# A bottleneck block on 8 cores: all of x held on chip, one image of r and s, depthwise stage by chunk

## The chip, the cores and the metric

The kernel runs on the 8 cores of one Trainium2 chip. Each core computes 4 of the 32 images, and no core exchanges data with another. The metric is device time in microseconds (us) of the slowest core. A profile is one execution, recorded on the slowest core; its span runs from that core's first to its last instruction. Engines: PE is TensorE (matmuls), DVE is VectorE, ACT is ScalarE, POOL is GpSimd, and SP is SyncE, which here only issues transfers (DMAs).

## The reference

For x of 32 x 56 x 56 x 512 in fp32, with 8 groups:

```
h = group_conv1x1(x, w1, b1)            # 512 -> 128 channels
h = relu(bn(h, bn1))
h = channel_shuffle(h, 8)
h = bn(bn(depthwise3x3(h, dw_w, dw_b), bn2), bn3)
h = bn(group_conv1x1(h, w2, b2), bn4)   # 128 -> 512 channels
return relu(x + h)
```

## The kernel before

**Tiling.** A core's 4 images are cut into 18 chunks of rows, all 56 pixels wide. Image 0 has chunks 0 and 1 of 7 rows (392 pixels) and chunks 2 to 4 of 14 rows (784 pixels); images 1 and 2 have four chunks of 14 rows each (5 to 8 and 9 to 12); image 3 has chunks 13 to 15 of 14 rows, and 16 and 17 of 7. So there are 14 full and 4 half chunks. A full chunk of x is 128 partitions (channels) x 3136 fp32 (four blocks of 128 channels, KC = 4, times 784 pixels), 1568 KB.

**Stages.** SP loads a chunk of x. PE's first convolution (`conv1`, L493) writes it to PSUM, and ACT's `relu_r` (L347) scales, biases and clips it to `r_sb`. The depthwise 3x3 stage works on `s_sb`: the centre tap (`centre`) writes s from r, on ACT (L357) or DVE (L430); eight more taps (L442, all on DVE) add shifted rows of r. Four "early" taps need no row of the next chunk, four "late" ones do. Then, for each of the four blocks of output channels, ACT's `seed` (L367) puts x plus bias into a pair of PSUM banks, PE's `conv2` (L505) adds the second convolution, and ACT's `relu_x` (L373) writes the result over x in `x_sb`. SP stores it from there. Constants are prepared in the first microseconds by DVE, ACT, POOL and PE.

**Groups.** In images 1 and 2 the depthwise stage takes two chunks at a time (GROUPING), so that chunks 5 to 12 form 4 groups; all other groups are one chunk. There are 14 groups. DVE runs in steps: step g interleaves the four late taps of group g-1 with the four early taps of group g, with the centre tap behind the first late one where it is DVE's. `conv2` of a chunk waits for all late taps of its whole group.

**Order of the work.** PE and ACT follow one list, `TURNS`. Turn `r c` is conv1 and relu_r of chunk c; turn `x c.k` is conv2 and relu_x of block k of chunk c. `LEADS[c]` says how many chunks ahead of the x turns `r c` stands, R_BEFORE before which block. Four pairs of PSUM banks go round over the turns, and ACT seeds two turns ahead.

**Buffers.** `x_sb` holds 14 full chunks' worth, so chunks 0 to 14 have places of their own and chunks 15, 16 and 17 are loaded over the results of the first chunks, when these are stored. `r_sb` holds two images, `s_sb` a ring of 4 groups. So r of images 2 and 3 waits for the taps of the image two before, and the centre tap of group g for conv2 of group g-4.

**SP's queue.** Loads of chunks 0 to 14, each waiting for the landing of the third load before it (OUTSTANDING = 3); stores of chunks 0 to 3; loads of chunks 15 to 17; stores of chunks 4 to 17. A store waits for relu_x and for the landing of the third store before it. Chunks 9 to 14 are stored in two halves of 784 KB each.

Of the kernel before, what the change touches and what calls it, by code (L numbers as in the profile page):

```python
# [23 lines left out]
MAX_N = FULL_ROWS * W  # L24
# [4 lines left out]

GROUPING = [[1, 1, 1, 1, 1]] + [[2, 2]] * (CORE_IMAGES - 2) + [[1, 1, 1, 1, 1]]  # L30
# [9 lines left out]
GROUP_CHUNKS = spans(sum(GROUPING, []))  # L40
N_CHUNKS, N_GROUPS = len(CHUNKS), len(GROUP_CHUNKS)
# [38 lines left out]
def placed():  # L80

    at, pos = [], 0
    for c in range(N_CHUNKS):
        if pos + KC * pixels(c) > X_SPACE:
            pos = 0
        at.append(pos)
        pos += KC * pixels(c)
    return at


PLACE = placed()
RESIDENT = next(c for c in range(1, N_CHUNKS) if PLACE[c] == 0)


def displaced(c):

    lo, hi = PLACE[c], PLACE[c] + KC * pixels(c)
    return [b for b in range(RESIDENT) if PLACE[b] < hi and lo < PLACE[b] + KC * pixels(b)] if c >= RESIDENT else []


def chunks_of(g):
    return range(*GROUP_CHUNKS[g])


def group_of(c):
    return next(g for g in range(N_GROUPS) if c in chunks_of(g))


def group_rows(g):

    first, last = CHUNKS[chunks_of(g)[0]], CHUNKS[chunks_of(g)[-1]]
    return first[0], first[1], last[2]


def ends_image(g):
    return group_rows(g)[2] == H


def last_group_of(image):
    return max(g for g in range(N_GROUPS) if group_rows(g)[0] == image)  # L120


def centres_until(g, by_act):

    return len([k for k in range(g + 1) if (k in CENTRES_BY_ACT) == by_act])

# [29 lines left out]
def build(nc, x, consts, out):  # L156
    ctx = ExitStack()
    with ctx:
# [13 lines left out]
        only_early = x_sb[:, PLACE[RESIDENT - 1]:PLACE[RESIDENT - 1] + KC * pixels(RESIDENT - 1)]  # L172
# [4 lines left out]
        zeros = s_sb[0:1, S_RING - 1, 0:C // 2].bitcast(BF16)  # L177
# [40 lines left out]
        def on_chip(c, lo=0, hi=KC):  # L218
            return x_sb[:, PLACE[c] + lo * pixels(c):PLACE[c] + hi * pixels(c)]
# [19 lines left out]
        def r_rows(image, lo, hi):  # L239
            return r_sb[:, image % R_RING, lo * W:hi * W]  # L240

        def s_of_group(g):
            return s_sb[:, g % S_RING, 0:sum(map(pixels, chunks_of(g)))]

        def s_of(c, lo, hi):

            at = first_pixel(c) - first_pixel(chunks_of(group_of(c))[0])
            return s_of_group(group_of(c))[:, at + lo:at + hi]
# [5 lines left out]
        @block.sync  # L254
        def _(sp):
            def load(c):
                for b in displaced(c):
                    sp.wait_ge(stored[b], 16 * len(store_parts(b)))
                sp.dma_start(on_chip(c), dram(x, c)).then_inc(loaded[c], 16)  # L259

            def store(c):
                for lo, hi in store_parts(c):
                    sp.wait_ge(out_ready, c * KC + hi)
                    sp.dma_start(dram(out, c, lo, hi), on_chip(c, lo, hi)).then_inc(stored[c], 16)

            sp.dma_start(const_sb[:, :], consts).then_inc(consts_in, 16)  # L266
            for c in range(RESIDENT):
                if c >= OUTSTANDING:
                    sp.wait_ge(loaded[c - OUTSTANDING], 16)
                if c == RESIDENT - 1:  # L270
                    sp.wait_ge(w2_ready, 1)
                load(c)
            for c in range(N_CHUNKS):
                if STORES_FIRST <= c < STORES_FIRST + OUTSTANDING:
                    sp.wait_ge(loaded[RESIDENT + c - STORES_FIRST], 16)
                elif c >= OUTSTANDING:
                    sp.wait_ge(stored[c - OUTSTANDING], 16 * len(store_parts(c - OUTSTANDING)))
                store(c)
                if c == STORES_FIRST - 1:
                    for late in range(RESIDENT, N_CHUNKS):  # L280
                        load(late)
            for c in range(N_CHUNKS):
                sp.wait_ge(stored[c], 16 * len(store_parts(c)))
# [48 lines left out]
        def _(act):  # L332
# [7 lines left out]
            def relu_r(t, c):  # L340
                image, lo, hi = CHUNKS[c]
                if c == 0:
                    act.wait_ge(bn1_ready, 1)
                if image >= R_RING:
                    act.wait_ge(tapped_late, N_LATE * (last_group_of(image - R_RING) + 1))
                act.wait_ge(c1_done, c + 1)
                nc.scalar.activation(by_bank(r_rows(image, lo, hi)), pair(t), ACT.Relu, bias=bias1,  # L347
                                     scale=scale1).then_inc(r_ready, 1)

            def centre(g):  # L350
                if g == 0:
# [4 lines left out]
                act.wait_ge(r_ready, GROUP_CHUNKS[g][1])  # L356
                nc.scalar.activation(s_of_group(g), r_rows(*group_rows(g)), ACT.Identity, bias=beta,  # L357
                                     scale=tap_column(0, 0)).then_inc(centred_act, 1)
# [16 lines left out]
            for t, (kind, n) in enumerate(TURNS):  # L375
                ahead = TURNS[t + SEEDS_AHEAD] if t + SEEDS_AHEAD < len(TURNS) else ("", 0)
                if ahead[0] == "x":
                    seed(t + SEEDS_AHEAD, ahead[1])
                if kind == "r":
                    relu_r(t, n)  # L380
                elif kind == "x":
                    relu_x(t, n)
                else:
                    copy_w2(t)
                for g in CENTRES_BY_ACT:
                    if t == centre_turn(g):
                        centre(g)

        @block.vector
        def _(dve):  # L390
# [35 lines left out]
            def centre(g):  # L426
                if g >= S_RING:
                    dve.wait_ge(c2_done, KC * GROUP_CHUNKS[g - S_RING][1])
                dve.wait_ge(r_ready, GROUP_CHUNKS[g][1])
                nc.vector.tensor_scalar(s_of_group(g), r_rows(*group_rows(g)), tap_column(0, 0), beta, ALU.mult,  # L430
                                        ALU.add).then_inc(centred_dve, 1)

            def tap(g, dr, dc, done):

                image, first, end = group_rows(g)
# [5 lines left out]
                dst = rows(s_sb[:, g % S_RING, (lo - first) * W:(hi - first) * W], -dc)  # L441
                nc.vector.scalar_tensor_tensor(dst, rows(r_rows(image, lo + dr, hi + dr), dc), tap_column(dr, dc), dst,  # L442
                                               ALU.mult, ALU.add).then_inc(done, 1)

            def early(g, k):
                if k == 0:
                    dve.wait_ge(r_ready, GROUP_CHUNKS[g][1])
                    by_act = g in CENTRES_BY_ACT
                    dve.wait_ge(centred_act if by_act else centred_dve, centres_until(g, by_act))  # L449
                else:  # L450
                    dve.wait_ge(tapped_early, N_EARLY * g + k)
                tap(g, *EARLY_TAPS[k], tapped_early)

            def late(g, k):
                if k == 0:
                    dve.wait_ge(tapped_early, N_EARLY * (g + 1))
                    dve.wait_ge(r_ready, GROUP_CHUNKS[g][1] + (not ends_image(g)))
                else:
                    dve.wait_ge(tapped_late, N_LATE * g + k)
                tap(g, *LATE_TAPS[k], tapped_late)  # L460
# [3 lines left out]
            for step in range(N_GROUPS + 1):  # L464

                for k in range(max(N_EARLY, N_LATE)):
                    if step >= 1 and k < N_LATE:
                        late(step - 1, k)
                    if k == 0 and step < N_GROUPS:
                        if step not in CENTRES_BY_ACT:  # L470
                            centre(step)
                    if step < N_GROUPS and k < N_EARLY:
# [3 lines left out]
        def _(pe):  # L476
# [20 lines left out]
            def conv2(t, u):  # L497
# [3 lines left out]
                if k == 0:  # L501
                    pe.wait_ge(tapped_late, N_LATE * (group_of(c) + 1))
                pe.wait_ge(seeded, u + 1)
                for h in range(pixels(c) // HALF):
                    last = nc.tensor.matmul(bank(t, h), w2_sb[:, k * P:(k + 1) * P], s_of(c, h * HALF, (h + 1) * HALF),  # L505
# [67 lines left out]
```

## Time and profile before

| | |
|---|---|
| time, median of 3 runs | 161.55 us (160.97 to 161.58) |
| the profiled execution's own time | 160.73 us |
| its span, slowest core (core 2) | 159.0 us; the other cores 156.5 to 157.9 us |
| busy | DVE 126.1, ACT 126.6, PE 128.7 us |
| DMA | 51.5 MB, the 16 engines taken for 96.0% of the span |
| HBM read, written | 25.81 MB, 25.69 MB |

Busy shares are averages over the span. The row of tenths shows where they lie: DMA reads 8 or 9 in each slice of 4 us after the first one until the very end, while DVE and ACT are full only from about 40 us on, DVE until about 138 us and ACT until about 148 us.

### The profile page before, as it was taken

What the parts mean: (1) busy time and instruction counts of PE and PEld (TensorE: products, weight loads), DVE (VectorE), ACT (ScalarE), POOL (GpSimd) and SP (SyncE); (2) the same over time, 40 slices, a digit from 0 to 9 for tenths busy, and PEclk for the clock granted to TensorE, in tenths of its full rate; (3) what the DMA queues carried; (4) which work ended last, traced back from release to release, by engine and by line L of the source; (5) the groups of instructions that cost most, each with busy time, mean ns of one, the idle gap of its engine ahead of it and who ended that gap; (6) DMA issues with size and microseconds to landing.
All of it is one profiled execution on the core that took longest, in us unless ns stands there. A gap on an engine that the chain in (4) does not pass through costs nothing.

```text
span 159.0 us, 1650 instructions; the slowest of 8 cores (156.5 to 159.0 us)
## 1 busy us (share of the span) xinstructions
PE 128.7 (81%) x528; PEld 55.4 (35%) x528; DVE 126.1 (79%) x136; ACT 126.6 (80%) x172; POOL 7.8 (5%) x30
## 2 busy tenths in 40 slices
PE   6261987899899795799999949999999999989100
PEld 2000432234344241454453525544443444433000
DVE  1419589999999999999999999999999999700000
ACT  3033299989999999199999994999999999999200
POOL 4382000000000000000000000000000000000000
PEclk9999999999999999599999996999999999999855
DMA  5899999999999999999999999999999999999981
GB/s 90 238 323 325 341 322 325 353 353 325 334 355 331 338 339 341 347 336 426 361 211 246 334 276 420 401 360 347 344 344 335 350 350 350 349 357 369 330 347 54
DMA packets 6199, 51.59 MB, mean 324 GB/s; under 512 B 688, under 2 KB 816, under 8 KB 3376
## 3 DMA queue, kind: packets, MB, share of 16 engines
q1 hardware_dynamic: 6192, 51.50, 96.0%
q8 instruction: 4, 0.07, 0.2%
q14 instruction: 3, 0.02, 0.1%
HBM read 25.81 MB, written 25.69 MB: 324 GB/s over the span
## 4 chain that ended last, share of the span: by engine, by line
DVE 38%; ACT 22%; issue 15%; DMA 9%; PE 8%; SPq 1%; DVEq 0%; ACTq 0%
DVE s_sb L442 36%; ACT ps L367 12%; DMA x_sb<-x 9%; ACT x_sb L373 8%; PE ps L505 6%; PE ps L493 2%; ACT r_sb L347 2%; DVE s_sb L430 1%; ACT s_sb L357 1%; SPq L259 1%; SPq L266 0%; DVEq L449 0%; ACTq L366 0%
## 5 line engine op out<-in xcount | busy, mean ns | idle before, releaser
L442 DVE SCALAR_TENSOR_TENSOR s_sb<-r_sb,const_sb,s_sb 128x770 f32<-128x770 f32 (+11 forms) x112 | 118.9, 1123 | 8.8 <-ACT s_sb L357 5.4
L505 PE MATMUL ps<-s_sb,w_sb 128*128 128x392 f32 x256 | 97.7, 524 | 9.0 <-DVE s_sb L442 4.7
L505 PEld LDWEIGHTS ps<-s_sb,w_sb 128*128 128x128 f32 x256 | 46.2, 195 | 61.0 <-ACT ps L367 20.7
L367 ACT ACTIVATE ps<-x_sb,work_sb 128x784 f32<-128x784 f32 (+1 forms) x72 | 65.7, 912 | 0.0
L373 ACT ACTIVATE x_sb<-ps 128x784 f32<-128x784 f32 (+1 forms) x72 | 57.0, 813 | 5.9 <-PE ps L505 5.9
L493 PE MATMUL ps<-x_sb,const_sb 128*32 128x392 f32 x256 | 27.4, 544 | 8.7 <-DMA x_sb<-x 8.7
L347 ACT ACTIVATE r_sb<-ps,work_sb 128x784 f32<-128x784 f32 (+1 forms) x18 | 17.4, 966 | 13.6 <-PE ps L493 13.6
L493 PEld LDWEIGHTS ps<-x_sb,const_sb 128*32 128x32 f32 x256 | 6.8, 114 | 26.4 <-issue 16.6
L357 ACT ACTIVATE s_sb<-r_sb,work_sb,const_sb 128x784 f32<-128x784 f32 (+2 forms) x7 | 8.0, 1139 | 0.2
L430 DVE TENSOR_SCALAR s_sb<-r_sb,const_sb,work_sb 128x784 f32<-128x784 f32 (+2 forms) x7 | 5.2, 742 | 0.0
L512 PE MATMUL ps<-s_sb 1*128 1x512 bf16 x8 | 3.6, 626 | 1.4 <-POOL s_sb L298 1.4
L403 DVE TENSOR_SCALAR sq_in<-const_sb 128x7 f32<-128x7 f32 x1 | 0.2, 171 | 3.0 <-DMA const_sb<-consts 3.0
L326 POOL TENSOR_SCALAR x_sb<-x_sb,work_sb 128x128 f32<-128x128 f32 x4 | 2.4, 618 | 0.1
L512 PEld LDWEIGHTS ps<-s_sb 1*128 1x128 bf16 x8 | 1.0, 135 | 3.0 <-issue 1.7
L483 PEld LDWEIGHTS ps<-x_sb 128*128 128x128 f32 x8 | 1.5, 283 | 1.3 <-issue 1.3
L334 ACT ACT_TABLE_LOAD x1 | 1.3, 1283 | 0.8 <-PEq L559 0.8
L483 PE MATMUL ps<-x_sb 128*128 128x128 f32 x8 | 1.7, 377 | 0.0
L323 POOL COPY x_sb<-const_sb 64x16 f32<-64x16 f32 x8 | 1.6, 194 | 0.5
L334 ACT ACTIVATE sq_out<-sq_in 128x7 f32<-128x7 f32 x1 | 0.2, 208 | 1.2 <-DVE sq_in L403 1.2
L338 ACT COPY w_sb<-ps 128x512 f32<-128x512 f32 x1 | 0.6, 575 | 0.0
L298 POOL MEMSET s_sb<- 1x512 bf16 x1 | 0.5, 514 | 0.3 <-POOLq L559 0.3
L329 POOL TENSOR_TENSOR work_sb<-work_sb,const_sb 128x4 f32<-128x4 f32 x1 | 0.5, 522 | 0.1
(28 smaller groups left out, 6.0 us busy)
## 6 DMA issues: line engine op xcount, KB each, us to landing
x_sb<-x SPq DMA_DIRECT2D x14, 1568.0 KB, 14.6
out<-x_sb SPq DMA_DIRECT2D x16, 784.0 KB, 12.2
out<-x_sb SPq DMA_DIRECT2D x8, 1568.0 KB, 13.5
x_sb<-x SPq DMA_DIRECT2D x4, 784.0 KB, 10.9
const_sb<-consts SPq DMA_DIRECT2D x1, 117.5 KB, 2.2
```

The source lines that it names most:

```text
L323: nc.gpsimd.tensor_copy(dst[:, :, at:at + 2], w2_dense[half, k]).then_inc(tables, 1)
L326: nc.gpsimd.tensor_scalar(diagonal[:, k], ident, scale4[:, k:k + 1], None, ALU.mult)\
L347: nc.scalar.activation(by_bank(r_rows(image, lo, hi)), pair(t), ACT.Relu, bias=bias1, scale=scale1).then_inc(r_ready, 1)
L357: nc.scalar.activation(s_of_group(g), r_rows(*group_rows(g)), ACT.Identity, bias=beta, scale=tap_column(0, 0)).then_inc(centred_act, 1)
L367: nc.scalar.activation(pair(t), by_bank(on_chip(c, k, k + 1)), ACT.Identity, bias=bias4[:, k:k + 1]).then_inc(seeded, 1)
L373: nc.scalar.activation(by_bank(on_chip(c, k, k + 1)), pair(t), ACT.Relu).then_inc(out_ready, 1)
L430: nc.vector.tensor_scalar(s_of_group(g), r_rows(*group_rows(g)), tap_column(0, 0), beta, ALU.mult, ALU.add).then_inc(centred_dve, 1)
L442: nc.vector.scalar_tensor_tensor(dst, rows(r_rows(image, lo + dr, hi + dr), dc), tap_column(dr, dc), dst, ALU.mult, ALU.add).then_inc(done, 1)
L483: last = nc.tensor.matmul(ps[:, 2 * (t % PAIRS), k * P:(k + 1) * P], w2_wide[:, k * P:(k + 1) * P], diagonal[:, k], start=(k == 0), stop=T ...
L493: last = nc.tensor.matmul(bank(t, h)[2 * MID * k:2 * MID * (k + 1)], w1_sb[:, k], x_sb[:, at:at + HALF], start=True, stop=True)
L505: last = nc.tensor.matmul(bank(t, h), w2_sb[:, k * P:(k + 1) * P], s_of(c, h * HALF, (h + 1) * HALF), start=False, stop=True, skip_group_c ...
L512: nc.tensor.matmul(ps[:, b], zeros[0:1, 0:P], zeros[:, :], start=True, stop=True).then_inc(banks_open, 1)
```

## The change

All of x gets a place of its own in `x_sb` (`place(c)` = 4 x the chunk's first pixel). SP then issues all 18 loads and after them the 18 stores; stores 0 to 3 wait for the landing of loads 14 to 17. `r_sb` and `s_sb` shrink to one image each. Groups are gone: centre, early and late taps and conv2's wait go chunk by chunk, 18 chunks. An r row is now overwritten by the next image's, so that relu_r of chunk c waits for late taps of the image before (`late_taps_below`: the first late tap of the chunk below the same rows), and its centre tap for conv2 of the image before at the same rows. LEADS, R_BEFORE and CENTRES_BY_ACT have other values: ACT does 11 centre taps, DVE 7 (chunks 0, 7, 10, 11, 14, 15, 17), where before ACT did those of 7 groups and DVE those of the other 7.

```
-X_SPACE = 14 * FULL_ROWS * W * KC
-S_RING = 4
-R_RING = 2
-GROUPING = [[1, 1, 1, 1, 1]] + [[2, 2]] * (CORE_IMAGES - 2) + [[1, 1, 1, 1, 1]]
-STORES_FIRST = 4
-LEADS = [3] * 6 + [4] * 2 + [5] * 2 + [6] * 5 + [4, 3, 3]
-R_BEFORE = [0, 1]
-CENTRES_BY_ACT = range(7)
+LEADS = [9, 5, 4, 3, 3, 4, 4, 4, 5, 4, 4, 5, 4, 4, 4, 4, 4, 4]
+R_BEFORE = [1, 3]
+CENTRES_BY_ACT = [1, 2, 3, 4, 5, 6, 8, 9, 12, 13, 16]
...
+def place(c):
+    return KC * first_pixel(c)
+def rows_used_by(c):
+    image, lo, hi = CHUNKS[c]
+    return [b for b in range(N_CHUNKS) if CHUNKS[b][0] == image - 1 and CHUNKS[b][1] < hi]
+def late_taps_below(c):
+    image, lo, hi = CHUNKS[c]
+    under = [b for b in range(N_CHUNKS) if CHUNKS[b][0] == image - 1 and CHUNKS[b][1] == hi]
+    return N_LATE * under[0] + 1 if under else N_LATE * (rows_used_by(c)[-1] + 1)
...
-        x_sb = sb("x_sb", [P, X_SPACE])
-        r_sb = sb("r_sb", [P, R_RING, H * W])
-        s_sb = sb("s_sb", [P, S_RING, max(map(len, map(chunks_of, range(N_GROUPS)))) * MAX_N])
+        x_sb = sb("x_sb", [P, CORE_IMAGES * H * W * KC])
+        r_sb = sb("r_sb", [P, H * W])
+        s_sb = sb("s_sb", [P, H * W])
...
-            for c in range(RESIDENT):
+            for c in range(N_CHUNKS):
                 if c >= OUTSTANDING:
                     sp.wait_ge(loaded[c - OUTSTANDING], 16)
...
             for c in range(N_CHUNKS):
-                if STORES_FIRST <= c < STORES_FIRST + OUTSTANDING:
-                    sp.wait_ge(loaded[RESIDENT + c - STORES_FIRST], 16)
-                elif c >= OUTSTANDING:
+                if c <= OUTSTANDING:
+                    sp.wait_ge(loaded[N_CHUNKS - 1 - OUTSTANDING + c], 16)
+                else:
                     sp.wait_ge(stored[c - OUTSTANDING], 16 * len(store_parts(c - OUTSTANDING)))
                 store(c)
-                if c == STORES_FIRST - 1:
-                    for late in range(RESIDENT, N_CHUNKS):
-                        load(late)
...
             def relu_r(t, c):
-                if image >= R_RING:
-                    act.wait_ge(tapped_late, N_LATE * (last_group_of(image - R_RING) + 1))
+                if image:
+                    act.wait_ge(tapped_late, late_taps_below(c))
...
-            def centre(g):
+            def centre(c):
-                if g >= S_RING:
-                    act.wait_ge(c2_done, KC * GROUP_CHUNKS[g - S_RING][1])
+                if image:
+                    act.wait_ge(c2_done, KC * (rows_used_by(c)[-1] + 1))
...
-            for step in range(N_GROUPS + 1):
+            for step in range(N_CHUNKS + 1):
...
             def conv2(t, u):
-                    pe.wait_ge(tapped_late, N_LATE * (group_of(c) + 1))
+                    pe.wait_ge(tapped_late, N_LATE * (c + 1))
```

The order on SP, before, from the load of chunk 13 to the store of chunk 6; what stands in brackets is the semaphores that a row waits for, and loaded and stored carry chunk numbers.

```order
L259 DMA x_sb<-x 128x3136 [waits loaded10]
L259 DMA x_sb<-x 128x3136 [waits w2_ready,loaded11]
L264 DMA out<-x_sb 128x1568 [waits out_ready] x2
L264 DMA out<-x_sb 128x3136 [waits out_ready]
L264 DMA out<-x_sb 128x3136 [waits out_ready,stored0]
L259 DMA x_sb<-x 128x3136 [waits stored1,stored0]
L259 DMA x_sb<-x 128x1568 [waits stored2] x2
L264 DMA out<-x_sb 128x3136 [waits out_ready,loaded15]
L264 DMA out<-x_sb 128x3136 [waits out_ready,loaded16]
L264 DMA out<-x_sb 128x3136 [waits out_ready,loaded17]
```

The same place of the changed kernel, from the load of chunk 14 to the store of chunk 4.

```order
L222 DMA x_sb<-x 128x3136 [waits loaded11]
L222 DMA x_sb<-x 128x3136 [waits loaded12]
L222 DMA x_sb<-x 128x1568 [waits loaded13]
L222 DMA x_sb<-x 128x1568 [waits w2_ready,loaded14]
L227 DMA out<-x_sb 128x1568 [waits out_ready,loaded14]
L227 DMA out<-x_sb 128x1568 [waits out_ready,loaded15]
L227 DMA out<-x_sb 128x3136 [waits out_ready,loaded16]
L227 DMA out<-x_sb 128x3136 [waits out_ready,loaded17]
L227 DMA out<-x_sb 128x3136 [waits out_ready,stored1]
```

The three late loads moved from behind the fourth store to ahead of the first, and they no longer wait for stores; the first four stores now wait for loads.

The order on DVE, before, one step of paired groups (late taps of chunks 5 and 6, early taps of chunks 7 and 8; shapes are rows x columns, 28 rows being two chunks).

```order
L442 SCALAR_TENSOR_TENSOR s_sb<-r_sb,const_sb,s_sb 128x27x55 [waits r_ready,tapped_early]
L442 SCALAR_TENSOR_TENSOR s_sb<-r_sb,const_sb,s_sb 128x28x55 [waits centred_act,r_ready]
L442 SCALAR_TENSOR_TENSOR s_sb<-r_sb,const_sb,s_sb 128x1568 [waits tapped_late]
L442 SCALAR_TENSOR_TENSOR s_sb<-r_sb,const_sb,s_sb 128x28x55 [waits tapped_early]
L442 SCALAR_TENSOR_TENSOR s_sb<-r_sb,const_sb,s_sb 128x28x55 [waits tapped_late]
```

The same engine in the changed kernel, the start of step 7 (late taps of chunk 6, centre and early taps of chunk 7).

```order
L404 SCALAR_TENSOR_TENSOR s_sb<-r_sb,const_sb,s_sb 128x14x55 [waits r_ready,tapped_early]
L392 TENSOR_SCALAR s_sb<-r_sb,const_sb,work_sb 128x784 [waits r_ready,c2_done]
L404 SCALAR_TENSOR_TENSOR s_sb<-r_sb,const_sb,s_sb 128x14x55 [waits centred_dve,r_ready]
L404 SCALAR_TENSOR_TENSOR s_sb<-r_sb,const_sb,s_sb 128x784 [waits tapped_late]
L404 SCALAR_TENSOR_TENSOR s_sb<-r_sb,const_sb,s_sb 128x14x55 [waits tapped_early]
```

Each paired tap of 28 rows has become two taps of 14 rows in two steps: 32 instructions (4 groups x 8 taps) have become 64.

The order on ACT in the changed kernel, around the x turns of chunk 6; the two L307 rows are relu_r of chunks 10 and 11.

```order
L328 ACTIVATE ps<-x_sb,work_sb 128x2x392 [waits loaded6,out_ready]
L307 ACTIVATE r_sb<-ps,work_sb 128x784 [waits c1_done,tapped_late]
L334 ACTIVATE x_sb<-ps 128x784 [waits c2_done]
L328 ACTIVATE ps<-x_sb,work_sb 128x2x392 [waits loaded6,r_ready]
L334 ACTIVATE x_sb<-ps 128x784 [waits c2_done]
L328 ACTIVATE ps<-x_sb,work_sb 128x2x392 [waits loaded7,out_ready]
L307 ACTIVATE r_sb<-ps,work_sb 128x784 [waits c1_done,tapped_late]
```

The wait on tapped_late was there before too, but counted taps of the image two before; now it counts taps of the image just before. With r of chunk 11, ACT's queue stands until DVE has done the first late tap of chunk 8, and the result of x turn 6.3 stands behind it.

## Rows read from the trace of the kernel before

**Rows 1.** The page: header, busy time, the span in 40 slices.

```profile
span 159.0 us, 1650 instructions; the slowest of 8 cores (156.5 to 159.0 us)
PE 128.7 (81%) x528; PEld 55.4 (35%) x528; DVE 126.1 (79%) x136; ACT 126.6 (80%) x172; POOL 7.8 (5%) x30
...
DMA  5899999999999999999999999999999999999981
```

**Rows 2.** The page: DMA queue and HBM traffic.

```profile
q1 hardware_dynamic: 6192, 51.50, 96.0%
...
HBM read 25.81 MB, written 25.69 MB: 324 GB/s over the span
```

**Rows 3.** Stretches, core 2: length, each engine's busy (instructions), PEclk, DMA share, GB/s.

```profile
10.00:60.00 50.00, 41.20 (x224) 16.63 (x224) 46.16 (x49) 42.27 (x58) 3.08 (x6) 1.00 1.00 336
60.00:78.00 18.00, 15.37 (x65) 7.54 (x64) 17.86 (x12) 14.36 (x19) 0.00 (x0) 0.91 1.01 365
78.00:95.00 17.00, 14.93 (x67) 6.85 (x66) 16.86 (x11) 17.00 (x23) 0.00 (x0) 1.00 0.99 271
95.00:105.00 10.00, 10.00 (x26) 5.49 (x25) 9.86 (x8) 7.95 (x11) 0.00 (x0) 0.83 1.01 395
...
0.00:60.00 60.00, 46.32 (x240) 17.86 (x240) 48.75 (x66) 44.23 (x60) 7.78 (x30) 1.00 0.96 313
60.00:105.00 45.00, 40.29 (x156) 19.87 (x155) 44.58 (x29) 39.30 (x51) 0.00 (x0) 0.92 1.00 336
105.00:150.00 45.00, 42.09 (x135) 17.70 (x133) 32.75 (x43) 43.09 (x63) 0.00 (x0) 1.00 1.01 350
```

**Rows 4.** Who waited on SP from 136.5 to 152 us: total, times, longest.

```profile
SPq L263 <- ACT x_sb L373: 10.3, 3, 4.8
SPq L264 <- DMA out<-x_sb: 5.3, 3, 2.9
```

**Rows 5.** SP's stores: ns of an issue min/median/max, first and last start; us to landing.

```profile
L264 SPq DMA_DIRECT2D out<-x_sb x24: 332/333/737, 60.7 to 150.4; - x24
...
DMA to landing us min/median/max: 8.1/13.5/22.3
```

**Rows 6.** Timeline of ACT, the last turns.

```profile
131.39 1.06 ACT L367 ACTIVATE ps<-x_sb,work_sb 128x784 f32<-128x784 f32 x1
...
132.93 1.06 ACT L367 ACTIVATE ps<-x_sb,work_sb 128x784 f32<-128x784 f32 x1
...
140.83 1.00 ACT L373 ACTIVATE x_sb<-ps 128x784 f32<-128x784 f32 x1
...
143.32 0.79 ACT L367 ACTIVATE ps<-x_sb,work_sb 128x392 f32<-128x392 f32 x1
...
144.21 0.79 ACT L367 ACTIVATE ps<-x_sb,work_sb 128x392 f32<-128x392 f32 x1
...
147.81 0.50 ACT L373 ACTIVATE x_sb<-ps 128x392 f32<-128x392 f32 x1 [0.21 <-PE ps L505]
```

**Rows 7.** Timeline of DVE: single-chunk steps and the end.

```profile
109.40 7.70 DVE L442 SCALAR_TENSOR_TENSOR s_sb<-r_sb,const_sb,s_sb 128x770 f32<-128x770 f32 x8
117.01 0.69 DVE L430 TENSOR_SCALAR s_sb<-r_sb,const_sb,work_sb 128x784 f32<-128x784 f32 x1
117.80 7.69 DVE L442 SCALAR_TENSOR_TENSOR s_sb<-r_sb,const_sb,s_sb 128x770 f32<-128x770 f32 x8
...
131.59 0.48 DVE L430 TENSOR_SCALAR s_sb<-r_sb,const_sb,work_sb 128x392 f32<-128x392 f32 x1
132.17 6.27 DVE L442 SCALAR_TENSOR_TENSOR s_sb<-r_sb,const_sb,s_sb 128x385 f32<-128x385 f32 x11
```

**Rows 8.** The chain that ended last, paired taps.

```profile
82.89 1.10 DVE s_sb L430
84.09 10.56 DVE s_sb L442 x6
```

**Rows 9.** Groups by form: instruction, busy us, mean ns.

```profile
L505 PE MATMUL ps<-s_sb,w_sb 128*128 128x392 f32 x256 | 97.7, 524 | 9.0 <-DVE s_sb L442 4.7 <-ACT ps L367 4.1
...
L357 ACT ACTIVATE s_sb<-r_sb,work_sb,const_sb 128x1568 f32<-128x1568 f32 x2 | 3.4, 1714 | 0.0
L357 ACT ACTIVATE s_sb<-r_sb,work_sb,const_sb 128x784 f32<-128x784 f32 x3 | 3.1, 1040 | 0.1
L357 ACT ACTIVATE s_sb<-r_sb,work_sb,const_sb 128x392 f32<-128x392 f32 x2 | 1.4, 712 | 0.1
```

**Rows 10.** What DVE and, after 20 us, ACT waited for.

```profile
DVE s_sb L442 <- ACT r_sb L347: 1.9, 1, 1.9
...
ACT x_sb L373 <- PE ps L505: 5.9, 5, 3.2
ACT r_sb L347 <- PE ps L493: 1.1, 3, 0.5
```

More of the change, by code:

```diff
@@ L77, in first_pixel, with ends_image, centres_until @@
     return CHUNKS[c][0] * H * W + CHUNKS[c][1] * W
[L80 to L125, printed above, removed]
+def place(c):
+    return KC * first_pixel(c)
+def ends_image(c):
+    return CHUNKS[c][2] == H
+def rows_used_by(c):
[5 more added lines that the diff above has]
+    return N_LATE * under[0] + 1 if under else N_LATE * (rows_used_by(c)[-1] + 1)
+def centres_until(c, by_act):
+    return len([k for k in range(c + 1) if (k in CENTRES_BY_ACT) == by_act])
 def turns():
@@ L141, with centre_turn @@
 TURNS = turns()
-def centre_turn(g):
-    t = TURNS.index(("r", chunks_of(g)[-1]))
-    return t + (t > TURNS.index(("x", 0)))
+def centre_turn(c):
+    t = TURNS.index(("r", c))
+    t += t > TURNS.index(("x", 0))
+    return max([t] + [TURNS.index(("x", b * KC + KC - 1)) for b in rows_used_by(c)])
 def store_parts(c):
@@ L218, in on_chip @@
         def on_chip(c, lo=0, hi=KC):
-            return x_sb[:, PLACE[c] + lo * pixels(c):PLACE[c] + hi * pixels(c)]
+            return x_sb[:, place(c) + lo * pixels(c):place(c) + hi * pixels(c)]
         def by_bank(ap):
@@ L237, in wait_for_pair, with r_rows, s_rows @@
                 eng.wait_ge({"r": r_ready, "x": out_ready, "w2": w2_ready}[kind], n + 1)
[L239 to L248, printed above, removed]
+        def r_rows(lo, hi):
+            return r_sb[:, lo * W:hi * W]
+        def s_rows(lo, hi):
+            return s_sb[:, lo * W:hi * W]
         def tap_column(dr, dc):
@@ L343, in relu_r @@
                     act.wait_ge(bn1_ready, 1)
[L344 to L345 removed]
+                if image:
+                    act.wait_ge(tapped_late, late_taps_below(c))
                 act.wait_ge(c1_done, c + 1)
[L347 removed]
+                nc.scalar.activation(by_bank(r_rows(lo, hi)), pair(t), ACT.Relu, bias=bias1,
                                      scale=scale1).then_inc(r_ready, 1)
[L350 to L351 removed]
+            def centre(c):
+                image, lo, hi = CHUNKS[c]
+                if c == CENTRES_BY_ACT[0]:
                     act.wait_ge(taps_ready, 1)
                     act.wait_ge(beta_ready, 1)
[L354 to L357 removed]
+                if image:
+                    act.wait_ge(c2_done, KC * (rows_used_by(c)[-1] + 1))
+                act.wait_ge(r_ready, c + 1)
+                nc.scalar.activation(s_rows(lo, hi), r_rows(lo, hi), ACT.Identity, bias=beta,
                                      scale=tap_column(0, 0)).then_inc(centred_act, 1)
@@ L384, in _ @@
                     copy_w2(t)
-                for g in CENTRES_BY_ACT:
-                    if t == centre_turn(g):
-                        centre(g)
+                for c in CENTRES_BY_ACT:
+                    if t == centre_turn(c):
+                        centre(c)
         @block.vector
@@ L424, in _, with centre, tap @@
                 .then_inc(taps_ready, 1)
[L426 to L430, printed above, removed]
+            def centre(c):
+                image, lo, hi = CHUNKS[c]
+                if image:
+                    dve.wait_ge(c2_done, KC * (rows_used_by(c)[-1] + 1))
+                dve.wait_ge(r_ready, c + 1)
+                nc.vector.tensor_scalar(s_rows(lo, hi), r_rows(lo, hi), tap_column(0, 0), beta, ALU.mult,
                                         ALU.add).then_inc(centred_dve, 1)
-            def tap(g, dr, dc, done):
-                image, first, end = group_rows(g)
+            def tap(c, dr, dc, done):
+                image, first, end = CHUNKS[c]
                 lo, hi = max(first, -dr), min(end, H - dr)
@@ L468, in _ @@
                         late(step - 1, k)
-                    if k == 0 and step < N_GROUPS:
+                    if k == 0 and step < N_CHUNKS:
                         if step not in CENTRES_BY_ACT:
                             centre(step)
-                    if step < N_GROUPS and k < N_EARLY:
+                    if step < N_CHUNKS and k < N_EARLY:
                         early(step, k)
```

43 lines of the change are left out of this document (20 added, 23 removed).

## Prediction

> **What bounds the kernel now.** I read the page first. DVE, ACT and PE are each busy for about four fifths of the span, which names nobody; the row of DMA tenths is full from the second slice to the last but one [rows 1], and the queue's packets take the 16 DMA engines for 96.0% of the span [rows 2]. So the next view is the one by stretches [rows 3]: the DMA share stands at 0.99 to 1.01 from 10 to 150 us, whatever is moved. The rate is not constant, though: 336 GB/s while there are only loads (10 to 60 us), 350 GB/s while there are only stores (105 to 150), and between them 365, then 271, then 395. Those three are the passage from loads to stores 0 to 3, the return to loads 15 to 17 with stores around them, and the passage to stores again.
>
> Third, the end, since a transfer can only be late there because of transfers or because its data are late. From 136.5 to 152 us SP waited 10.3 us for relu_x and 5.3 us for stores to land [rows 4]: both are near. The last store was issued at 150.4 us and landed 8.1 us or more later [rows 5]. Its data were ready at 147.81 + 0.50 = 148.3 us [rows 6]. So the kernel is bound by DMA, but compute is only 2.1 us ahead of it at the last store. These two clocks decide everything below: **the transfers' clock** and **the compute clock**.
>
> **The transfers.** The change moves the same bytes with one passage from loads to stores where there were two and a return. By 60 us 313 x 60 = 18.78 MB have moved, all loads, in both kernels (same loads, same waits). Left are 25.81 - 18.78 = 7.03 MB of loads and 25.69 MB of stores [rows 2, 3]. At 336 and 350 GB/s that is 20.9 + 73.4 us, ending at 154.3 us. The kernel before, counted in the same way, has at 150 us moved 18.78 + 336 x 45 + 350 x 45 = 49.65 of 51.50 MB and ends nominally at 155.3 us. That is a gain of 1.0 us. The passage itself is worth something more: in 60 to 78 us the rate was 365 where loads and stores on their own average 343, which is 22 x 18 = 0.40 MB, or 1.1 us. The changed kernel has this passage once (about 78 to 95 us, stores 0 to 3 beside the last loads). The return that it drops cost 72 x 17 = 1.22 MB, the second passage that it drops gave 45 x 10 = 0.45 MB; the difference, 0.77 MB, is 2.2 us, which agrees with 1.0 + 1.1 = **2.1 us earlier**. Bounds: 0 if the three odd rates are only one average of 336 (which is what 60 to 105 us has as a whole [rows 3]) seen in pieces; 3.5 us (1.22 MB) if only the loss goes and the second gain is somehow kept.
>
> The Trainium skill, "HBM Reference", section Specifications, gives about 358 GB/s per core when both cores of a pair stream, whatever the direction. By it the order of the bytes is worth nothing: 51.5 MB at one ceiling. The 336 and 350 of the trace sit under that figure, but 365 and 395 do not, so I give this rule less than half of the weight; it is rival A.
>
> **The depthwise stage on DVE.** A single-chunk step of eight taps takes 117.01 - 109.40 = 7.61 us, 0.951 us a tap; with a centre tap 117.80 - 109.40 = 8.40, so a centre is 0.79; half-chunk taps are 6.27 / 11 = 0.57 and a half centre 132.17 - 131.59 = 0.58 [rows 7]. A paired tap is 10.56 / 6 = 1.76 us, a paired centre 84.09 - 82.89 = 1.20 [rows 8]. 32 paired taps become 64 single ones: 32 x (2 x 0.951 - 1.76) = +4.5 us. DVE's centres were two pairs, three full and two half; they are five full and two half, one of which (chunk 0) falls in the start, where DVE waited 1.9 us for chunk 2's r in any case [rows 10]: 5 x 0.79 - 2 x 1.20 - 3 x 0.79 - 0.58 = -1.4 us. DVE has no other wait after 20 us, so its end moves from 132.17 + 6.27 = 138.4 to **141.5 us**.
>
> The Trainium skill, "VectorE: DVE Perf Modes", section The TRN2 errata, speaks against this change: each VectorE instruction pays a fixed cost, 58 cycles of 0.96 GHz by its table and about 151 by its own measurement. For 32 more instructions that would be 1.9 or 5.0 us; the row's 4.5 us is near the second, and I use the row.
>
> **ACT.** Its centres were 3.4 + 3.1 + 1.4 = 7.9 us; nine full and two half ones are 9 x 1.04 + 2 x 0.71 = 10.8, +2.9 us [rows 9]. Against this, conv2 no longer waits for a whole pair: the 5.9 us in which relu_x waited for PE [rows 10] are mostly the hole at the end of a paired step, and can go. Two new places can hold ACT. Relu_r of chunk 11 waits for the first late tap of chunk 8, at the start of DVE's step 9, while it stands behind x turns 6.0 to 6.2, which may run from the end of step 7: ACT has 1.5 (a conv2: 97.7 / 64 [rows 9]) + 3 x 1.54 + 0.89 (relu_r, an estimate near half a seed-and-relu pair) = 7.0 us of work there, the wait ends one step plus two taps after the start, 7.61 + 1.9 = 9.5: a stall of 2.5 us. Relu_r of chunk 8 has the same in small, about 1 us. What is queued behind it is x turn 6.3 and the x turns of chunk 7; DVE needs chunk 11's r only two steps later, so DVE doesn't wait. The turns of chunk 7 hold neither relu_r nor centre (4 x 1.54 = 6.2 us against a step of 7.6 to 8.4), so ACT is back in step at once. A seed and relu pair is 1.54 us (132.93 - 131.39), in half chunks 0.89 (144.21 - 143.32) [rows 6].
>
> **The one-image buffers.** Centre c waits for conv2 of the chunk four before. That conv2 may start when DVE ends step c-3 and takes ACT and PE about 8 us, a step; the centre comes two steps after. The cover is a whole step of about 8 us. I cost both rings at 0, and a full step's slip of ACT would be needed to open them.
>
> **The end.** From DVE's end back: step 18 is four half taps (2.3), step 17 eight half taps and a centre (5.1), so chunk 15's late taps end at 141.5 - 7.4 - 0.6 = 133.5. Then 1.5 us for the first conv2, 6.2 for chunk 15's four turns, 8 x 0.89 = 7.1 for chunks 16 and 17: last result at **148.3 us**, the same as before. DVE's 3.1 us come out of the lag that ACT has now: before, chunk 15's last relu_x starts at 140.83, though its taps ended 8 x 0.57 + 0.58 + 2.3 + 0.6 us ahead of DVE's end, at 130.4. Bounds of this clock: 148.3, and 148.3 + 3.1 = 151.4 us if ACT keeps its lag.
>
> **The sum.** Transfers -2.1 us; compute allows 150.4 - 148.3 = 2.1 us. Two clocks that come in together end a little later than either, since each store still needs both; I take 0.4 off and forecast -1.7 us on the profiled execution: span 157.3, own time 160.73 - 1.7 = 159.0. The median of the runs shown is 0.8 above that execution, so the forecast for the median is 161.55 - 1.7 = **159.9 us**. A start or end term is not in it: loads 0 to 14 and the unevenness of the last 8 us, after the last issue, are as before.
>
> **The rivals.**
>
> *A, the order of the bytes is worth nothing.* For it: 336 over 60 to 105 us as a whole, the rate of loads alone. Against: stores alone run at 350, and 271 is far below anything else. The gain is then 0 to 0.7 us: 161.2 us.
>
> *B, compute becomes the bound.* DVE is 4.5 us of taps heavier, ACT 2.9 us of centres, and if ACT keeps its lag (+3.1) and doesn't make good chunk 11's stall (+2.5), the last result comes at 153.9. It decides from 150.4 us, 2.1 us later than now: from there the kernel is slower than before. At 151.4 the loss is 1.0 us, at 153.9 up to 3.5: 162.5 to 165, 163 as the likeliest. For it: DVE has no wait after 20 us [rows 10], and ACT is busy for 43.1 of the 43.3 us from 105 us to its end [rows 3]. Against: the steps above, and ACT's 7.0 us of waits after 20 us [rows 10].
>
> *C, more is gained.* The return cost 1.22 MB; if stores after a single passage keep part of the 395 for longer, transfers come 3.5 us earlier, and compute's 148.3 caps the gain at 2.1 us, plus up to 1 us at the end, where the last store would find fewer ahead of it: 158.5 us.
>
> **Chances.** Forecast 0.50 (158.9 to 160.6), A 0.24, B 0.18, C 0.08. Half a per cent is 0.8 us and is about what a measurement of this kernel tells from no change. Faster by more: forecast and C and a little of A, 0.59. Within: most of A, a little of the others, 0.23. Slower: 0.18, B. The range takes in A and C and B to about its middle: 158.3 to 163.0 us.
>
> **What would show it.** In the changed profile: stores only from about 80 us on; no stretch near 271 GB/s, one stretch near 365 or more; 350 afterwards; DVE's end near 141.5 with no wait after 20 us; a wait of relu_r of 2 to 3 us near 75 us; last result near 148.3 and the last store issued within 1 us of it. Wrong would be: SP waiting for relu_x with nothing in flight (B), or a single passage at a flat 336 to 350 with the last store still issued near 150 (A).

## The result: 2.5 us faster, and the profile after

The changed kernel takes 158.63 us (median of 6 runs, 158.13 to 158.89), the kernel before 161.16 us on the same chip (6 runs, 160.65 to 161.58). The ratio is 0.9839, 95% interval 0.9813 to 0.9866: faster by 1.6%, where 159.9 us, 1.0% under the median then known, had been forecast. The time lies in the range; the gain, 2.5 us, is about half as large again as the forecast one, 1.7 us. Three more measurements on other chips gave 0.9874 (0.9839 to 0.9908), 0.9856 (0.9823 to 0.9890) and 0.9841 (0.9821 to 0.9860). Now and then an execution is over 1.5% slower than the others of its kernel; medians and ratios here leave those out.

The page of the changed kernel: header, busy time, DMA tenths and rate in 40 slices of the span, HBM traffic.

```profile
span 157.2 us, 1703 instructions; the slowest of 8 cores (155.3 to 157.2 us)
PE 127.8 (81%) x528; PEld 53.8 (34%) x528; DVE 129.8 (83%) x168; ACT 128.7 (82%) x176; POOL 8.3 (5%) x30
...
DMA  5899999999999999999999999999999999999991
GB/s 82 233 313 335 322 342 332 345 343 335 331 344 329 345 348 343 332 335 335 342 393 418 329 355 348 361 345 347 348 337 334 355 342 356 348 356 367 346 330 53
...
HBM read 25.81 MB, written 25.69 MB: 328 GB/s over the span
```

Against [rows 1], DVE has 3.7 us more work and ACT 2.1, and the span is 1.8 us shorter: work was added and the kernel got faster. The same bytes move. In the rate row the first 19 slices are loads, at about 340 GB/s from the fifth on; the first store is issued at 73.7 us; slices 21 and 22, the end of the passage to stores, stand at 393 and 418 GB/s; from slice 25 on it is stores at about 350. The rate row of the kernel before has 426 at the first passage, then 211 and 246 where the late loads are under way, then 420 and 401:

```profile
GB/s 90 238 323 325 341 322 325 353 353 325 334 355 331 338 339 341 347 336 426 361 211 246 334 276 420 401 360 347 344 344 335 350 350 350 349 357 369 330 347 54
```

The stretches of [rows 3] in the changed kernel (columns as there):

```profile
10.00:60.00 50.00, 42.46 (x212) 16.85 (x212) 46.36 (x57) 41.56 (x59) 3.87 (x7) 1.00 1.00 337
60.00:78.00 18.00, 17.60 (x74) 7.50 (x71) 17.93 (x20) 17.92 (x24) 0.00 (x0) 1.00 0.99 338
78.00:95.00 17.00, 16.72 (x70) 7.28 (x69) 16.72 (x20) 17.00 (x22) 0.00 (x0) 1.00 1.02 373
95.00:105.00 10.00, 9.38 (x38) 3.81 (x36) 9.93 (x11) 10.00 (x14) 0.00 (x0) 1.00 1.00 349
60.00:105.00 45.00, 43.70 (x180) 18.59 (x176) 44.58 (x49) 44.92 (x58) 0.00 (x0) 1.00 1.01 353
105.00:150.00 45.00, 36.53 (x125) 17.11 (x124) 36.29 (x47) 40.20 (x59) 0.00 (x0) 1.00 1.01 349
```

The 271 GB/s is gone. Over 60 to 105 us 353 GB/s stand where 336 did: 17 x 45 = 0.77 MB more, 2.2 us at 350 GB/s, which is the prediction's figure; on other cores and chips the same stretch is worth 0.70 to 0.90 MB, as shown below. In 78 to 95 us the one passage gives (373 - 343) x 17 = 0.51 MB, where 0.40 was predicted. Before and after that stretch nothing changed: 337 for 336, 349 for 350.

Compute's side, as in [rows 4 to 7]: DVE's last taps, ACT's last relu_x, SP's stores, and what SP waited for from 136 to 152 us. L226 is the wait for relu_x ahead of a store, L227 the store itself.

```profile
135.62 6.27 DVE L404 SCALAR_TENSOR_TENSOR s_sb<-r_sb,const_sb,s_sb 128x385 f32<-128x385 f32 x11
...
146.40 0.50 ACT L334 ACTIVATE x_sb<-ps 128x392 f32<-128x392 f32 x1 [0.22 <-PE ps L468]
...
L227 SPq DMA_DIRECT2D out<-x_sb x24: 332/332/454, 73.7 to 148.7; - x24
...
DMA to landing us min/median/max: 8.0/13.1/14.5
...
SPq L226 <- ACT x_sb L334: 10.9, 3, 5.3
SPq L227 <- DMA out<-x_sb: 1.8, 1, 1.8
```

DVE ends at 141.9 us (141.5 predicted), 3.5 us later than before. The last result is there at 146.9 us, 1.4 us *earlier* than before. The last store is issued at 148.7 us, 1.7 us earlier than before, and it waited 1.8 us for the landing of store 14: transfers still set the end, and compute is 1.8 us ahead of them, as it was 2.1 before.

### The profile page after: what moved, and what is told of

It is laid out like the page before. It is cut to its first block, busy times and chain, and to the rows that moved or that the text cites. A ratio compares the mean times of both kernels' runs of the same rounds, so it can differ in the third digit from the quotient of the medians.

```text
span 157.2 us, 1703 instructions; the slowest of 8 cores (155.3 to 157.2 us)
## 1 busy us (share of the span) xinstructions
PE 127.8 (81%) x528; PEld 53.8 (34%) x528; DVE 129.8 (83%) x168; ACT 128.7 (82%) x176; POOL 8.3 (5%) x30
## 4 chain that ended last, share of the span: by engine, by line
DVE 57%; issue 16%; DMA 9%; PE 6%; ACT 4%; SPq 1%; DVEq 0%
DVE s_sb L404 55%; DMA x_sb<-x 9%; PE ps L468 4%; DVE s_sb L392 2%; PE ps L455 2%; ACT x_sb L334 2%; ACT ps L328 1%; ACT s_sb L318 1%; ACT r_sb L307 1%; SPq L222 1%; SPq L229 0%; DVEq L411 0%
## 5 line engine op out<-in xcount | busy, mean ns | idle before, releaser
L404 DVE SCALAR_TENSOR_TENSOR s_sb<-r_sb,const_sb,s_sb 128x770 f32<-128x770 f32 (+7 forms) x144 | 123.3, 921 | 4.4 <-ACT r_sb L307 2.1
L468 PE MATMUL ps<-s_sb,w_sb 128*128 128x392 f32 x256 | 96.7, 512 | 8.8 <-DVE s_sb L404 5.1
L468 PEld LDWEIGHTS ps<-s_sb,w_sb 128*128 128x128 f32 x256 | 44.4, 189 | 61.2 <-ACT ps L328 22.8
L328 ACT ACTIVATE ps<-x_sb,work_sb 128x784 f32<-128x784 f32 (+1 forms) x72 | 64.9, 902 | 0.0
L334 ACT ACTIVATE x_sb<-ps 128x784 f32<-128x784 f32 (+1 forms) x72 | 55.7, 803 | 2.2 <-PE ps L468 2.1
L307 ACT ACTIVATE r_sb<-ps,work_sb 128x784 f32<-128x784 f32 (+1 forms) x18 | 17.6, 977 | 13.6 <-PE ps L455 13.5
L318 ACT ACTIVATE s_sb<-r_sb,work_sb,const_sb 128x784 f32<-128x784 f32 (+1 forms) x11 | 11.4, 1037 | 0.1
L392 DVE TENSOR_SCALAR s_sb<-r_sb,const_sb,work_sb 128x784 f32<-128x784 f32 (+1 forms) x7 | 4.4, 632 | 3.8 <-ACT r_sb L307 3.8
L286 POOL TENSOR_SCALAR x_sb<-x_sb,work_sb 128x128 f32<-128x128 f32 x4 | 3.0, 772 | 0.1
```

Of the source, the lines that this page charges most:

```text
L286: nc.gpsimd.tensor_scalar(diagonal[:, k], ident, scale4[:, k:k + 1], None, ALU.mult)\
L307: nc.scalar.activation(by_bank(r_rows(lo, hi)), pair(t), ACT.Relu, bias=bias1, scale=scale1).then_inc(r_ready, 1)
L318: nc.scalar.activation(s_rows(lo, hi), r_rows(lo, hi), ACT.Identity, bias=beta, scale=tap_column(0, 0)).then_inc(centred_act, 1)
L328: nc.scalar.activation(pair(t), by_bank(on_chip(c, k, k + 1)), ACT.Identity, bias=bias4[:, k:k + 1]).then_inc(seeded, 1)
L334: nc.scalar.activation(by_bank(on_chip(c, k, k + 1)), pair(t), ACT.Relu).then_inc(out_ready, 1)
L392: nc.vector.tensor_scalar(s_rows(lo, hi), r_rows(lo, hi), tap_column(0, 0), beta, ALU.mult, ALU.add).then_inc(centred_dve, 1)
```

## The experiments

Theory T: the kernel is bound by transfers, and the return from stores to loads costs what the change gains. The rivals: the finer depthwise stage made part of the gain, or compute still has a share in the end. All times are medians; each run is compared with the kernel before on its own chip.

### The changed kernel again

> The changed kernel again, unaltered, beside the kernel before on the same chip, so that the other runs of this chip have it to be measured against. Theory T (transfers: one return from stores to loads less is worth about 2 us): 2.1 to 2.7 us faster than the kernel before. If the 0.8 us by which the medians moved more than the two profiled executions was chance, the gain here is near 1.8 us; if not, near 2.5.

160.27 us against 162.86: 2.6 us by the medians, 2.1 us by the ratio of 0.9874. The gain is known here to about half a microsecond. This chip is 1% slower as a whole (10 to 60 us at 328 GB/s instead of 337).

### The old order of transfers alone

```
-            for c in range(N_CHUNKS):
+            for c in range(15):
...
+                if 4 <= c < 4 + OUTSTANDING:
+                    sp.wait_ge(loaded[15 + c - 4], 16)
...
                 store(c)
+                if c == 3:
+                    sp.wait_ge(stored[0], 16)
+                    sp.wait_ge(stored[1], 16)
+                    load(15)
+                    sp.wait_ge(stored[2], 16)
+                    load(16)
+                    sp.wait_ge(w2_ready, 1)
+                    load(17)
```

> The changed kernel with the old order of transfers alone: loads 15 to 17 stand behind store 3 again and wait for stores 0 to 2. Buffers, DVE, ACT and PE are as changed. Theory T: the return costs its 1.2 MB again (a stretch near 271 GB/s) and the gain is gone, within 0.5 us of the kernel before. Rival R1 (the finer depthwise stage, whose last result came 1.4 us earlier, made the gain): still 1.5 to 2.5 us faster than before. Rival R2 (each has a share): 0.7 to 1.3 us faster than before.

163.09 us; ratio to the kernel before 1.0025 (1.0006 to 1.0044). So everything else in the change, one-image buffers, single-chunk taps, new LEADS, costs 0.2 to 0.4 us, and the order of transfers gives 163.09 - 160.27 = 2.8 us by the medians, 2.5 us by the two ratios (1.0025 - 0.9874), give or take 0.6. R1 and R2 are refuted. The stretches of this run (columns as above):

```profile
60.00:78.00 18.00, 17.61 (x81) 7.23 (x74) 17.93 (x21) 17.95 (x23) 0.00 (x0) 1.00 1.01 362
78.00:95.00 17.00, 16.71 (x70) 7.28 (x70) 16.72 (x19) 17.00 (x23) 0.00 (x0) 1.00 1.01 272
95.00:105.00 10.00, 9.38 (x39) 4.03 (x38) 9.93 (x12) 10.00 (x14) 0.00 (x0) 1.00 0.99 377
60.00:105.00 45.00, 43.71 (x187) 18.54 (x180) 44.58 (x50) 44.95 (x57) 0.00 (x0) 1.00 1.00 331
```

The 272 is back, in a kernel whose DVE and ACT work just as in the changed one. After it comes 377 where the kernel before had 395 on another chip: the loss is whole, the extra rate behind it smaller. Its last store was issued at 153.2 us, 4.5 us behind its last result.

### Transfers without computation

The two copies keep only SP's queue: the constants, the loads, and each store behind its own load.

> Only the transfers of the changed kernel, in its order (18 loads, then 18 stores, each store behind its own load and the landing waits as they are); all computation is left out, so the output is x. It measures the floor of the transfers. Theory T: 156 to 158 us, at most 1 us under the changed kernel, since its compute was ahead of its transfers at the end. Rival R3 (ACT's and DVE's traffic in SBUF slows the transfers): 3 us or more under it.

> As the copy in the new order, but with loads 15 to 17 behind store 3, as before the change. Theory T: 1.5 to 2.5 us slower than the copy in the new order, with the same three stretches as the kernel before (about 365, 271 and 395 GB/s). Rival A (the order of bytes is worth nothing): within 0.5 us of it.

New order 158.39 us, old order 161.64: with no computation at all the order is worth 3.2 us (3.0 by the ratios 0.9929 and 0.9743), more than the 1.5 to 2.5 expected. The old order's stretches (POOL, PEclk, DMA share, GB/s), then the new order's:

```profile
60.00:78.00 18.00, 0.00 (x0) 1.00 1.00 361
78.00:95.00 17.00, 0.00 (x0) 1.00 1.01 277
95.00:105.00 10.00, 0.00 (x0) 1.00 1.00 364
60.00:105.00 45.00, 0.00 (x0) 1.00 1.00 330
```

```profile
60.00:78.00 18.00, 0.00 (x0) 1.00 0.99 331
78.00:95.00 17.00, 0.00 (x0) 1.00 1.01 372
95.00:105.00 10.00, 0.00 (x0) 1.00 1.01 353
60.00:105.00 45.00, 0.00 (x0) 1.00 1.00 351
```

The DMA share is 1.00 in both, so a full share says nothing of the rate. The changed kernel is 160.27 - 158.39 = 1.9 us above its own copy; that is neither the expected 1 us at most nor R3's 3 us or more. Where it arises can be read in part. From 150 to 158 us the cores moved 197 GB/s in the mean in the changed kernel and 148 in its copy, so that 0.4 MB more was left to move at 150 us, 1.1 us at 350 GB/s. About half of that was lost in the first 60 us, where the mean rate is 308 GB/s against 311. What loses it was not found.

### How near compute is

Three variants of the changed kernel. In the first the late taps of chunks 13 to 17 are left out, so that it does not compute the whole result:

```
...
-                tap(c, *LATE_TAPS[k], tapped_late)
+                if c < 13:
+                    tap(c, *LATE_TAPS[k], tapped_late)
...
-                    pe.wait_ge(tapped_late, N_LATE * (c + 1))
+                    pe.wait_ge(tapped_late, N_LATE * min(c + 1, 13))
+                    pe.wait_ge(tapped_early, N_EARLY * (c + 1))
```

In the second more centres are DVE's, in the third five stores are under way:

```
-CENTRES_BY_ACT = [1, 2, 3, 4, 5, 6, 8, 9, 12, 13, 16]
+CENTRES_BY_ACT = [1, 2, 3, 4, 5, 6, 8]
```

```
-                else:
-                    sp.wait_ge(stored[c - OUTSTANDING], 16 * len(store_parts(c - OUTSTANDING)))
+                elif c >= 6:
+                    sp.wait_ge(stored[c - 5], 16 * len(store_parts(c - 5)))
```

> The changed kernel again, for the next three runs of this chip to be measured against. Expected 2.0 to 2.7 us faster than the kernel before, as the two measurements so far.

> The changed kernel without the late taps of chunks 13 to 17 (left out of the result), so that DVE ends some 15 us sooner and the last results come earlier, as far as ACT allows. Transfers are untouched. Theory T (transfers set the end): within 0.4 us of the changed kernel. Rival (the compute clock still takes part, as in the prediction's 0.4 us and more): 0.5 to 2 us faster than it.

> The changed kernel with the centre taps of chunks 9, 12, 13 and 16 on DVE instead of ACT: 3 x 0.79 + 0.58 = 3.0 us more on DVE, the last result near 149.9 us instead of 146.9, past the landing of store 14 at which the last store is issued now (148.7). Theory T with a compute clock 1.8 us behind it: the last store 1.2 us later, but fewer transfers ahead of it, so 0 to 1.2 us slower than the changed kernel. Rival (any lateness of compute is added in full): 3 us slower.

> The changed kernel with five stores under way instead of three. Theory T: the 16 DMA engines are taken throughout, so the same within 0.4 us. Rival (the landing waits leave engines that finish early without work, and the uneven last 8 us come from it): 0.5 to 1.5 us faster than the changed kernel.

The changed kernel took 158.53 us, the light one 158.78, the one with more centres on DVE 158.30, the one with five stores 158.56; the kernel before 161.05. The ratios are 0.9856, 0.9864, 0.9850 and 0.9853, each known to 0.003 or 0.004, which is 0.5 to 0.7 us: by them the four can't be told apart. The span as a mean over all cores and executions is known to about 0.1 us: 155.96, 155.98, 155.54 and 155.94 us. So earlier results gave nothing, and more centres on DVE did no harm.

The last result moved as meant. ACT's last relu_x in the changed kernel and in the light one, both on core 0, and then in the one with more centres on DVE, on core 6:

```profile
147.23 0.50 ACT L334 ACTIVATE x_sb<-ps 128x392 f32<-128x392 f32 x1 [0.21 <-PE ps L468]
```

```profile
144.82 0.50 ACT L334 ACTIVATE x_sb<-ps 128x392 f32<-128x392 f32 x1 [0.21 <-PE ps L471]
```

```profile
149.28 0.50 ACT L334 ACTIVATE x_sb<-ps 128x392 f32<-128x392 f32 x1 [0.21 <-PE ps L468]
```

So 4.5 us of difference in the compute clock, on both sides of the changed kernel's (2.4 us earlier, about 2 us later), cost nothing that was measured. Why a late result is free for a while shows on core 0 of the second variant:

```profile
L227 SPq DMA_DIRECT2D out<-x_sb x24: 332/333/533, 74.9 to 150.2; - x24
...
DMA to landing us min/median/max: 5.2/11.0/13.8
```

Its last store was issued at 150.2 us, 1.9 us later than on core 0 of the changed kernel on this chip (148.3), but the shortest landing is 5.2 us instead of 8.0. That there was less ahead of it is the likely reason. Where more lateness starts to cost wasn't measured.

### What the price of a return hangs on

Copies again. The new order is the base; one has two returns, one puts each load from the seventh on between two stores, one holds only the last half chunk behind store 3, one has loads 15 to 17 behind store 8. In the last two no store waits for a late load to land, as stores 4 to 6 do in the kernel before.

> The copy in the new order again (one passage from loads to stores), to measure the next two against on the same chip: 156 to 159 us.

> Transfers alone, with two returns from stores to loads: loads 0 to 11, stores 0 to 3, loads 12 to 14, stores 4 to 7, loads 15 to 17, the rest. If each return has its price, 2 x 3.2 = 6.4 us slower than the copy in the new order (5 to 8). Rival (only the first return costs, or only stores-before-loads at that point of the program): 3 to 4 us slower, as with one return.

> Transfers alone, six loads and then store and load in turn, three under way: loads and stores mixed nearly throughout. If the cost belongs to each switch of direction over the whole chip, 12 loads behind stores cost 10 us and more. Rival (the cost is one of a long stretch of stores whose debt is paid at the return; a fine mixture runs at one steady rate): within 4 us of the copy in the new order.

> Transfers alone, new order, but for one load: chunk 17's half chunk (784 KB) stands behind store 3. If the price of a return goes with the return itself, 2 to 3.5 us slower than the copy in the new order (which was 0.972 to 0.974 of the kernel before); if it goes with the bytes that are loaded behind stores (784 of 3136 KB), 0.5 to 1 us slower.

> Transfers alone, with loads 15 to 17 behind store 8 instead of store 3. If a return costs the same wherever it stands, 2.5 to 3.7 us slower than the copy in the new order; if the price grows with the bytes stored before it (about 12.5 MB instead of 4.7), 5 us and more.

Base 156.92 us, with the kernel before at 161.43 on that chip (ratio 0.9720; 0.9743 on the other chip). Two returns: 163.38 us, +6.5, twice the 3.2 of one. In turn: 164.97 us, about 8 more (9 by the ratio, 1.0269) for twelve loads behind stores, so neither 10 and more, as a price for each switch would have it, nor within 4. A fine mixture costs less for each switch, and is the worst order that was tried. The half chunk: ratio 0.9860 (0.9832 to 0.9889), which with a base of 0.972 to 0.974 is +1.9 to 2.2 us for a quarter of the bytes: between the two expectations, nearer to that of a price of the return itself. Behind store 8: ratio 0.9973 (0.9953 to 0.9993), +3.7 to 4.1 us with 2.7 times the bytes stored ahead. That is more than the 3.0 to 3.2 behind store 3, but each figure is uncertain by about 0.5 us, and they come from different chips. As both pay without a store that waits for a late load, those waits alone are not the price. The rate row of the page with two returns shows each one, 224 and 199 GB/s at the first, 208 and 252 at the second, behind a passage with 425 and 432:

```profile
GB/s 80 260 325 333 314 345 330 342 351 351 327 342 339 344 425 367 224 199 379 283 271 327 432 355 333 208 252 331 243 425 375 355 347 350 347 359 345 362 379 115
```

### A second profile of the kernel before

> The kernel before, submitted as an own run, to have a second profile of it from the same chip as one of the changed kernel. If the first profile of it was a favourable execution, its rate over 60 to 105 us, 335 to 344 GB/s by core in the first profile, is lower here (329 to 337, as in the old order's run); if it is again 335 to 344, the missing part of the gain lies elsewhere, after 150 us.

> The changed kernel beside it: 351 to 356 GB/s over 60 to 105 us on every core, and 2.0 to 2.7 us faster than the kernel before.

Before 160.43 us as a run of its own, the changed kernel 157.72 (ratio 0.9841). The stretch 60 to 105 us of before, then after, both on core 1, their slowest:

```profile
60.00:105.00 45.00, 40.00 (x155) 19.78 (x148) 44.58 (x30) 38.98 (x50) 0.00 (x0) 0.92 1.01 335
```

```profile
60.00:105.00 45.00, 43.80 (x180) 18.62 (x184) 44.58 (x50) 44.95 (x57) 0.00 (x0) 1.00 1.01 355
```

Over the cores before has 335 to 345 GB/s and after 354 to 357; in the first pair of profiles it was 335 to 344 and 353 to 356. So in this stretch the first profile of the kernel before was not a favourable one. Here the stretch is worth 20 x 45 = 0.90 MB on the slowest core, 2.6 us; as a mean over the cores it is 16 x 45 = 0.72 MB, 2.1 us, and 0.70 MB, 2.0 us, in the first pair. The median of the slowest core's span went from 158.6 to 156.0 us, and the mean over all cores from 157.6 to 155.3: 2.6 and 2.3 us.

The two profiled executions of the first pair, 160.73 and 158.89 us, are only 1.8 us apart because the one lies 0.4 us below its kernel's median (161.16) and the other 0.3 us above its own (158.63).

## Why the prediction was right and where it was wrong

- **What bounds the kernel** was right: transfers, with compute 2.1 us ahead. The copies show the order's effect without any compute.
- **The steps that failed** are two terms of the sum, which came to -1.7 us where 2.5 was measured. The first is the discount: "Two clocks that come in together end a little later than either ... I take 0.4 off". Results 2.4 us earlier left the mean span where it was (155.98 for 155.96 us, each known to about 0.1), and results 2 us later did not lengthen it, so the runs give no reason to take anything off. The transfers set the end, and a store that comes late lands sooner after its issue (5.2 us instead of 8.0). The second is the transfers' term.
- **The transfers' term** (2.1 us) was right in kind, and low: with the rest of the change held fixed, the order was worth 2.5 to 2.8 us in the kernel (give or take 0.6) and 3.0 to 3.2 in the copies. Of its three parts, the loss of the return, 1.22 MB, was again 1.2 in the old order's run. The extra rate of the second passage, predicted at 0.45 MB, was (377 - 350) x 10 = 0.27 there. That of the single passage, predicted at 0.40, was 0.51. With 2.1 forecast instead of 1.7 the gain would still have been 0.4 short of the 2.5 measured; that is about what this term was low by, less the 0.2 to 0.4 us that the rest of the change costs.
- **The base.** The forecast of 159.9 stood on a median of 3 runs, 161.55; with 6 runs it is 161.16. That is 0.4 of the 1.3 us between forecast and result.
- **Luck.** The span of the profiled execution was forecast at 157.3 us and is 157.2. That is chance: the prediction put every median 0.8 us above its profiled execution, and the changed kernel's is 0.3 us below.
- **DVE**: 141.5 predicted, 141.9 measured; 0.951 us a tap held. The 32 more taps were paid, 0.142 us for each tap split in two, but off the path. The Trainium skill ("VectorE: DVE Perf Modes", section The TRN2 errata) has a fixed cost for each VectorE instruction, and this agrees with it.
- **ACT**: the wait of 2.5 us at relu_r of chunk 11 did not come. In the timeline below (lines between left out) ACT is free at 73.52 us, 0.84 us after the start of the seed, as the pair 68.70 and 69.54 shows; relu_r of chunk 11 starts at 73.83, 0.3 us later. The end of the wait was reckoned rightly: chunk 6's last late tap ends near 64.2 us, and 9.5 us later is 73.7. ACT came to it 2.3 us later than the 7.0 us of the prediction allow. Ahead of relu_x of turn 6.0 (68.00) stood still the last relu_x of chunk 5 (65.53) and a centre tap (L318), which the 7.0 us leave out. So the time reckoned as a stall was spent on work.

```profile
65.53 0.95 ACT L334 ACTIVATE x_sb<-ps 128x784 f32<-128x784 f32 x1
66.23 1.18 ACT L318 ACTIVATE s_sb<-r_sb,work_sb,const_sb 128x784 f32<-128x784 f32 x1
67.16 1.05 ACT L328 ACTIVATE ps<-x_sb,work_sb 128x784 f32<-128x784 f32 x1
68.00 0.95 ACT L334 ACTIVATE x_sb<-ps 128x784 f32<-128x784 f32 x1
68.70 1.06 ACT L328 ACTIVATE ps<-x_sb,work_sb 128x784 f32<-128x784 f32 x1
69.54 1.14 ACT L307 ACTIVATE r_sb<-ps,work_sb 128x784 f32<-128x784 f32 x1
...
72.68 1.08 ACT L328 ACTIVATE ps<-x_sb,work_sb 128x784 f32<-128x784 f32 x1
73.83 1.00 ACT L307 ACTIVATE r_sb<-ps,work_sb 128x784 f32<-128x784 f32 x1
```

- **The last result**: 148.3 predicted, 146.9 measured. The last two turns have no seed beside them any more, so the eight half turns after chunk 15 took 6.5 us and not 7.1, and chunk 15 was 0.8 us sooner.
- **The one-image buffers** at 0 were right: after 22 us DVE has no wait, and the old order's run puts the whole rest of the change at 0.2 to 0.4 us.
- **Rival A** (one ceiling, direction doesn't matter) is refuted by both copies: 161.64 against 158.39 us with the same bytes. The Trainium skill's figure in "HBM Reference", section Specifications, about 358 GB/s per core with both cores of a pair streaming, is near the stores' 349 to 353; the loads' 337 lie 6% under it, the slices at 418 to 432 above, and those near 200 far below. **Rival B** (compute becomes the bound) did not come; 3 us more on DVE did not bring it about. **Rival C** (158.5 us) is nearest in size, but not as it was told: compute at 146.9 us was no cap, and the extra rate behind the single passage was 0.11 MB, 0.3 us, above the predicted, not the whole 395 kept.

**Open.** Why a return costs 2 to 4 us was not settled: about two thirds of its price is there with a quarter of the bytes, and whether it grows with the stores ahead is within the noise. Whether the cause is the core's own transfers or those of the other cores could not be told, since all cores run the same program. Nor is it settled why the changed kernel is 1.6 to 2.2 us above its copy; less work on DVE and more stores under way did not shorten it. No variant was clearly faster than the changed kernel; with more centres on DVE the mean span was 0.4 us shorter, the slowest core's time the same.

## What to carry to other kernels

When the DMA share is full, read the rate by stretches and ask what each stretch moves: here 17 us at 271 GB/s under a full share were where the gain came from. If the data fit on chip, load everything and then store everything; each return to loads behind stores cost 2 to 4 us, and mixing throughout cost 8 to 9. An engine off the path may take more work, 3.5 us here, for such an order, but try how far with a heavier and a lighter version and don't charge for two clocks that merely come close.

## What the runs showed of the hardware

At the end of a passage from loads to stores the rate is 418 to 432 GB/s for one slice of some 4 us, well above the stores' steady 350; with loads behind stores it falls to 199 to 252 for about two slices. The second is not made good by the first: over 60 to 105 us one return leaves 330 to 336 on the slowest core where a single passage leaves 351 to 356. It is much the same with and without computation on the core.
